# Other places for the numerators' copies and products, an earlier last turn of the maxima, a shorter gate

### What does this kernel compute?

```
x = x + layernorm(attention(layernorm(x)))      # 32 heads of 16, 8 KV heads, rotary, causal softmax, wo
x = x + layernorm(ffn(layernorm(x)))

def ffn(x):                                      # E = 8 experts, R = 16, SCALING = 1, top 2
    result = x @ W_base.T + b_base
    logits = x @ W_gate.T
    probs = softmax(logits)
    top_p, top_i = top_k(probs, 2)
    top_p = top_p / sum(top_p)
    route_w = sum(one_hot(top_i, E) * top_p[..., None], axis=-2)
    h = einsum('bnd,erd->bner', x, A)
    hw = h * route_w[..., None]
    return result + einsum('bner,eor->bno', hw, B) * SCALING
```

### What was edited?

1. ScalarE's copy of the first sequence's numerators (`attn_high_part(0)`) is issued at step 29 instead of 27.
2. GpSimd's subtraction for the low part of sequences 0 and 1 comes at steps 31 and 39 instead of 28 and 36.
3. GpSimd's product for sequence 2 is issued after the last step instead of in step 42, so that the residual of token tile 1 (step 43) stands ahead of it.
4. The last group's maxima are transposed, copied and stacked five steps after its first scores instead of six.
5. The gate takes its maxima from PSUM directly, ScalarE forms the difference of the two largest inside its exponential, and the division by the sum is moved into the last product. A tile's gate has nine operations on VectorE instead of twelve.
6. The norms 0 and 2 no longer form `nmr`, which only norms 1 and 3 read.

```diff
+MAX_STEP = {4 * gi + MAX_LAG - (gi == GROUPS - 1): gi for gi in range(GROUPS)}
...
             for n in range(MAX_LAG, STEPS + 5):
-                for lag, count, what in ((MAX_LAG, GROUPS, stack_max), (PV_LAG + 3, GROUPS, send_out),
+                if n in MAX_STEP:
+                    stack_max(MAX_STEP[n])
+                for lag, count, what in ((PV_LAG + 3, GROUPS, send_out),
...
                 b, r = divmod(n - PV_LAG - 12, 8)
-                if r == 0 and 0 <= b < BATCH - 1:
+                if r == 0 and 0 <= b < BATCH - 2:
                     divide(b)
-                if r == 2 and 0 <= b < BATCH - 2:
+                if r == 5 and 0 <= b < BATCH - 2:
                     attn_low_part(b)
...
+            divide(BATCH - 2)
             for s in range(2, TILES + 5):
                 residuals(s)
...
                 if 0 <= t3 < TILES:
-                    act.wait_ge(gap_ready, t3 + 1)
-                    nc.scalar.activation(gate[:, t3 % 2, 1:2], gate[:, t3 % 2, 0:1], ACT.Exp).then_inc(gexp_ready, 1)
+                    act.wait_ge(top_ready, t3 + 1)
+                    nc.scalar.activation(gate[:, t3 % 2, 1:2], gate[:, t3 % 2, 8:9], ACT.Exp, scale=-1.0,
+                                         bias=gate[:, t3 % 2, 9:10]).then_inc(gexp_ready, 1)
...
-                if n == PV_LAG + 13:
+                if n == PV_LAG + 15:
                     attn_high_part(0)
...
+                if k in (0, 2):
+                    return
                 nc.vector.scalar_tensor_tensor(out=nmr[:, k, t:t + 1], in0=mv[:, k, t, 0:1], scalar=-1.0,
...
-                link(nc.vector.tensor_copy(ga[:, 48:56], logits))
-                link(nc.vector.max(ga[:, 8:16], ga[:, 48:56]))
-                nc.vector.tensor_tensor(ga[:, 0:1], ga[:, 9:10], ga[:, 8:9], ALU.subtract).then_inc(gap_ready, 1)
-                link(nc.vector.max_index(gate_i[:, t % 2, :], ga[:, 8:16], ga[:, 48:56]))
+                nc.vector.max(ga[:, 8:16], logits).then_inc(top_ready, 1)
+                dve.wait_ge(top_ready, t + 1)
+                link(nc.vector.max_index(gate_i[:, t % 2, :], ga[:, 8:16], logits))
                 link(nc.vector.tensor_copy(ga[:, 16:18], gate_i[:, t % 2, 0:2]))
+                nc.vector.tensor_scalar(ga[:, 24:32], iota_sb[:, :], ga[:, 16:17], None, ALU.is_equal)\
+                    .then_inc(first_hot, 1)
...
-                link(nc.vector.tensor_scalar(ga[:, 2:3], ga[:, 1:2], 1.0, None, ALU.add))
-                link(nc.vector.reciprocal(ga[:, 3:4], ga[:, 2:3]))
-                link(nc.vector.tensor_tensor(ga[:, 4:5], ga[:, 1:2], ga[:, 3:4], ALU.mult),
-                     nc.vector.tensor_scalar(ga[:, 24:32], iota_sb[:, :], ga[:, 16:17], ga[:, 3:4],
+                link(nc.vector.tensor_scalar(ga[:, 2:3], ga[:, 1:2], 1.0, None, ALU.add),
+                     nc.vector.tensor_scalar(ga[:, 32:40], iota_sb[:, :], ga[:, 17:18], ga[:, 1:2],
                                              ALU.is_equal, ALU.mult))
-                link(nc.vector.tensor_scalar(ga[:, 32:40], iota_sb[:, :], ga[:, 17:18], ga[:, 4:5],
-                                             ALU.is_equal, ALU.mult))
-                link(nc.vector.tensor_tensor(ga[:, 40:48], ga[:, 24:32], ga[:, 32:40], ALU.add))
+                dve.wait_ge(first_hot, t + 1)
+                link(nc.vector.reciprocal(ga[:, 3:4], ga[:, 2:3]),
+                     nc.vector.tensor_tensor(ga[:, 40:48], ga[:, 24:32], ga[:, 32:40], ALU.add))
...
-                nc.vector.tensor_tensor(hw[:, t % 2, :].rearrange("p (e r) -> p e r", r=RANK),
-                                        down.rearrange("p (e r) -> p e r", r=RANK),
-                                        ga[:, 40:48].unsqueeze(2).broadcast_to([P, EXPERTS, RANK]), ALU.mult)\
-                    .then_inc(hw_ready, 1)
+                nc.vector.scalar_tensor_tensor(out=hw[:, t % 2, :].rearrange("p (e r) -> p e r", r=RANK),
+                                               in0=down.rearrange("p (e r) -> p e r", r=RANK), scalar=ga[:, 3:4],
+                                               in1=ga[:, 40:48].unsqueeze(2).broadcast_to([P, EXPERTS, RANK]),
+                                               op0=ALU.mult, op1=ALU.mult).then_inc(hw_ready, 1)
```

More of the change, by code:

```diff
@@ L239, in build @@
         cat_psum = sem("cat_psum")
-        gap_ready = sem("gap_ready")
+        top_ready = sem("top_ready")
+        first_hot = sem("first_hot")
         gexp_ready = sem("gexp_ready")
@@ L689, in _ @@
                                          scale=float(HEAD_DIM) ** -0.5).then_inc(exp_done, 1)
-                gi, r = divmod(n - MAX_LAG, 4)
-                if r == 0 and 0 <= gi < GROUPS:
+                if n in MAX_STEP:
+                    gi = MAX_STEP[n]
                     act.wait_ge(mt_psum, gi + 1)
@@ L1196, in _ @@
                     project(4, 2 * KC - sum(MATMULS_4[n:]), MATMULS_4[n])
-                gi, r = divmod(n - MAX_LAG, 4)
-                if r == 0 and 0 <= gi < GROUPS:
-                    turn_max(gi, n)
+                if n in MAX_STEP:
+                    turn_max(MAX_STEP[n], n)
                 gi, r = divmod(n - PV_LAG, 4)
```

### What did one profiled run look like?

How to read it: one execution, slowest core, us unless ns; L and a number is a source line. 1 busy time by engine, 2 the same in 40 slices (tenths; PEclk the granted TensorE clock), 3 DMA queues, 4 the chain that set the end, 5 groups by cost and what they waited for, 6 DMA issues and landing times.

```text
span 256.6 us, 3812 instructions
## 1 busy us (share of the span) xinstructions
PE 207.1 (81%) x1292; PEld 125.6 (49%) x1304; DVE 169.8 (66%) x398; ACT 135.3 (53%) x238; POOL 118.6 (46%) x93
## 2 busy tenths in 40 slices
PE   0599999987878799799939994998299888997760
PEld 0575734443444445344414340146289767885640
DVE  1893437769898867678744514155477988898875
ACT  2241603312148779696527766353174585787771
POOL 8100506524377868695257437830555052323031
PEclk9999999999999999999986999599869999999996
DMA  6995079997983066767411230403310001100113
GB/s 167 372 376 213 4 244 211 281 299 153 246 258 68 1 218 157 149 119 184 71 46 28 64 63 28 84 8 86 84 43 0 3 0 41 45 22 19 41 42 124
DMA packets 34067, 29.89 MB, mean 117 GB/s; under 512 B 3968, under 2 KB 29568, under 8 KB 34048
## 3 DMA queue, kind: packets, MB, share of 16 engines
q1 hardware_dynamic: 34048, 29.65, 43.4%
HBM read 17.19 MB, written 10.09 MB: 106 GB/s over the span
## 4 chain that ended last, share of the span: by engine, by line
PE 27%; DVE 19%; DMA 15%; SPq 13%; issue 12%; POOL 7%; ACT 5%; POOLq 1%; ACTq 0%; DVEq 0%
DMA region_b<-q_scr 5%; DMA rden_bc<-r_scr 4%; PE ps L1083 4%; PE ps L1098 3%; PE ps L998 3%; SPq L370 3%; SPq L368 3%; DVE stats L742 3%; POOL attn_t L483 3%; DMA q_scr<-region_c 3%; PE ps L974 3%; PE ps L988 3%; SPq L310 3%; PE ps L1057 2%; PE ps L1146 2%
## 5 line engine op out<-in xcount | busy, mean ns | idle before, releaser
L916 DVE TENSOR_REDUCE nmax<-ps 128x4 f32<-128x1024 f32 x32 | 39.2, 1223 | 16.8 <-PE ps L1057 16.6
L511 POOL TENSOR_SCALAR_AFFINE_SELECT region_a<-region_a 128x1024 f32<-128x1024 f32 x32 | 35.4, 1110 | 23.3 <-ACT region_a L688 22.9
L1083 PE MATMUL ps<-region_b,kst 98*128 98x512 bf16 x96 | 28.8, 404 | 6.6 <-ACT region_a L685 4.6
L688 ACT ACTIVATE region_a<-ps 128x1024 f32<-128x1024 f32 x32 | 32.7, 1022 | 0.7 <-PE ps L1083 0.6
L685 ACT ACTIVATE region_a<-ps 128x512 f32<-128x512 f32 x32 | 19.2, 600 | 21.3 <-PE ps L1083 20.7
L988 PE MATMUL ps<-region_a,region_c 128*128 128x512 f32 x64 | 29.0, 598 | 0.0
L1098 PE MATMUL ps<-region_a,v_aug 128*32 128x512 f32 x192 | 27.2, 641 | 1.9 <-POOL region_a L511 1.9
L913 DVE TENSOR_REDUCE nmax<-ps 128x4 f32<-128x512 f32 x32 | 21.8, 683 | 7.5 <-PE ps L1041 7.2
L553 ACT ACTIVATE std<-mv,eps_sb 128x1 f32<-128x1 f32 x32 | 9.4, 293 | 31.8 <-DVE mv L743 31.8
L547 ACT ACT_TABLE_LOAD x17 | 21.8, 1283 | 1.1 <-PEq L1243 0.8
L1057 PE MATMUL ps<-kst,region_b 96*128 96x128 bf16 x256 | 20.0, 222 | 1.5 <-DVE nmax L916 0.8
(11 more groups left out here) (105 smaller groups left out, 428.5 us busy)
## 6 DMA issues: line engine op xcount, KB each, us to landing
region_b<-q_scr SPq DMA_DIRECT2D x8, 768.0 KB, 6.5
q_scr<-region_c SPq DMA_DIRECT2D x8, 384.0 KB, 3.4
x_sb<-x SPq DMA_DIRECT2D x8, 256.0 KB, 5.9
q_scr<-region_c SPq DMA_DIRECT2D x8, 256.0 KB, 3.3
attn_t<-o_sb SPq DMA_DIRECT2D x32, 64.0 KB, 2.3
rden_bc<-r_scr SPq DMA_DIRECT2D x8, 256.0 KB, 3.2
out<-region_b SPq DMA_DIRECT2D x8, 256.0 KB, 2.0
kst<-k_scr SPq DMA_DIRECT2D x8, 192.0 KB, 3.1
```

The lines of the kernel that those rows point to most:

```text
L511: pool.affine_select(out=blocks, in_=blocks, compare_op=ALU.is_ge, fill=0.0, base=0, pattern=[[0, 2], [0, REP], [1, P]], channel_multiplie ...
L688: nc.scalar.activation(probs[:, u % PRING, 1:3, :], ps[:, 4:6, :], ACT.Exp, scale=float(HEAD_DIM) ** -0.5).then_inc(exp_done, 1)
L916: nc.vector.tensor_reduce(nmax[:, gi % 2, 1, heads], ps[:, 1:3, :].rearrange("p a (r k) -> p r a k", r=REP), AX.XY, ALU.max, negate=True). ...
L1083: last = nc.tensor.matmul(ps[:, 3 + j, :], kst[0:TROWS, slot, k, kt * P:(kt + 1) * P], qst[0:TROWS, slot, k * REP:(k + 1) * REP, qt * P:(q ...
```

### How fast was the old version?

| | us |
|---|---|
| median of 3 runs | 260.05 (258.24 to 263.81) |
| the profiled execution, its own time | 258.29 |
| span of the profile | 256.6 |
| TensorE busy | 207.1 (81%) |
| VectorE busy | 169.8 (66%) |
| ScalarE busy | 135.3 (53%) |
| GpSimd busy | 118.6 (46%) |

### Faster or slower?

New time over old: 0.956, so faster.

The changed kernel takes 248.53 us (median of 4; 245.89 to 250.10) against 259.14 us for the kernel before (median of 4; 257.66 to 263.81). The ratio is 0.956, with a 95% interval of 0.950 to 0.962: faster by 4.4%, or 11.4 us of 258. A kernel's executions fall into a shorter and a longer kind, and a ratio in this document is taken from the shorter ones alone, for the changed kernel those of 245.89 and 247.41 us.

What follows compares the result with a forecast made beforehand. Bound by engines whose head operation waits for the denominators' way through DRAM. Terms 4 + 4.5 + 1 + 0.5 + 4 = 14 us, discounted to 12, gave 248 us, between 243.5 and 253.5 in 8 of 10 cases.

Steps and rivals of the forecast that it cites:

- GpSimd's product behind the residual: Start of the tile pipeline: VectorE idles 5.9 us for tile 1's residual; with the residual ahead, 4.5 us off.
- ScalarE's copy two steps later: Attention steps: the copy's 6.6 us wait for GpSimd's product holds TensorE 4.4 us; two steps later, 4 us off.
- The last maxima a step earlier: Attention steps: the earlier last maxima are worth half a us.
- The gate: Tile pipeline and tail: fewer small products and shorter gates give together some 4 us.
- small products that had lasted until a GpSimd operation ended: Tile pipeline: two small gate products cost 4.0 and 3.2 us in all; perhaps half of that leaves the path.
- The caveat in the forecast: Tile pipeline: only perhaps half the small products' cost goes, since the remaining sum can be caught in the same way.
- three gates: Behind the last output projection VectorE alone sets the pace; three gates, each 0.6 us shorter, give nearly 2 us.
- TensorE's clock: TensorE ran at a reduced granted clock after both gaps; shorter gaps should give back about 1 us.
- discount from 14 to 12 us: Whole kernel: the terms' sum of 14 us is cut to 12, as waits re-form on the same DMA chain.

### Why was the prediction right in its sum, and where its steps were off?

The forecast was 248 us, within 243.5 and 253.5; the kernel took 248.53 us (0.956 of the time before, where 0.954 was forecast). The main cause of the gain is that two waits for the softmax denominators, which come back through DRAM, no longer stand at the head of an engine's order with other work behind them, and that the gate takes less of VectorE's time. Of the three, the largest is the order of GpSimd's product and the residual: with it alone put back the kernel took 252.82 us, against 250.96 us with ScalarE's copy alone put back and 253.21 us with the gate alone put back. By the ratios to the kernel before, which ran beside each (changed kernel 0.956), these are 5.9, 4.9 and 5.0 us of 258; the differences below are of this kind, known to some 2 to 3 us, and the rank of the three is taken from the ratios and lies within that.

- **GpSimd's product behind the residual.** The forecast took off 4.5 us. With the product alone put back the kernel was 5.9 us slower, and VectorE's idle time for the residual of tile 1, 5.91 us before and 0.55 us after, was 5.73 us again. This is the largest part by the ratios, and the mechanism was as forecast. As to size, one execution of each gives 4.6 us: from GpSimd's residual of tile 0 to the end it is 80.7 us with the product put back and 76.1 us in the changed kernel. So it isn't shown that 4.5 us was too low.
- **ScalarE's copy two steps later.** The forecast took off 4 us for TensorE's stop of 4.37 us. With the copy alone put back the kernel was 4.9 us slower and TensorE stopped for 4.84 us. In two kernels with the copy at its new place and no collision of VectorE with GpSimd's product, TensorE had no stop of over 0.6 us there. Right by itself, but it wasn't all that was moved inside the steps. With all places there put back (copy, low parts, last maxima) the kernel was only 2.9 us slower.
- **The low parts' new steps.** The forecast gave them no term, and with the term for the last maxima that is the step that failed. At step 31 GpSimd's subtraction begins 0.1 us ahead of the second operation of VectorE's split of the maxima (their conversion into two bf16 parts), which then takes 2.33 us instead of 0.19 and holds the inversion of the next denominators. With the copy at its old step, moving low parts and last maxima to their new places made the kernel slower by 2.0 us (0.975 against 0.967), and in the traces the spread of those denominators came 3.2 us later (24.48 instead of 21.24 us behind GpSimd's first product). The held split alone isn't the price: with the first low part at step 30 the split wasn't held, and the spread was no earlier (22.4 against 22.5 us) and the kernel no faster. How the loss divides between low parts and last maxima stays open.
- **The last maxima a step earlier, "worth half a us".** Not borne out: with the old place (six steps behind the group's first scores) put back the ratio was 0.957 against 0.956, which can't tell a gain from a loss of this size. The forecast looked only at TensorE's wait for the maxima. It didn't follow the DMA queue, in which the two issues now stand ahead of the spread of the denominators and delay it by 1.3 us (6.93 against 5.65 us from store to spread). TensorE's wait moved from the maxima's DMA (1.81 us, then 0.91 us for the mask behind GpSimd's product) to that mask alone (4.90 us in the changed kernel), so in these two executions the earlier place lost 2.2 us.
- **The gate.** The forecast took off some 4 us, half of them because small products that had lasted until a GpSimd operation ended would be gone. With the old gate and the unused `nmr` put back the kernel was 5.0 us slower, but not for that reason. The time that VectorE's operations lost in this way in the tile pipeline was much the same, 8.7 us with the new gate and 8.9 us with the old one: other small operations are caught instead. The caveat in the forecast ("the remaining sum can be caught in the same way") should have been the term. What is left is length: where nothing is held, the choice takes 0.82 instead of 0.95 us from its first operation to the bias, the weights 0.97 instead of 1.57 us from the sum with a constant to the end of the last product, and `nmr` 0.08 us less, together 0.8 us a tile. Behind the last output projection it is 27.2 us to the end against 29.4 us with the old gate put back, 2.2 us for three gates, where the forecast had nearly 2 us. An even period gives 0.1 to 0.2 us (7.60 and 7.76 against 7.80 and 7.90 us), as TensorE fills 7.50 of its 7.60 us. That the other 2 to 3 us come from the periods where VectorE set the pace is argued and wasn't tested.
- **TensorE's clock.** The forecast took 1 us for the two gaps together. In the slice of 180 to 190 us the mean granted clock (1.00 is the upper level of 2.4 GHz) was 0.68 before, behind a stop of 4.66 us, and is 1.00 after; eight products that took 2.53 us there take 1.45 us at the full clock, so this gap alone gave back about 1 us. Behind the earlier gap the mean of 130 to 150 us was 0.83 before and is 0.91 after in the profiled execution, which still had a stop of 2.56 us there, and 1.00 in the two kernels whose split wasn't held. So 1 us for both may be too little, which no run measured apart. A third fall, at 160 to 170 us, which the forecast didn't name, stayed (0.68 before, 0.66 after), behind a stop that grew from 1.87 to 4.90 us in the profiled execution. The rows of before, and then of after (stretch, length, busy PE, PEld, DVE, ACT, POOL, clock, DMA):

```profile
160.00:170.00 10.00, 9.65 (x40) 3.03 (x41) 2.77 (x5) 4.53 (x5) 6.91 (x6) 0.68 0.27 55
180.00:190.00 10.00, 5.34 (x22) 4.74 (x21) 5.49 (x21) 4.87 (x8) 5.28 (x4) 0.68 0.26 55
...
160.00:170.00 10.00, 8.87 (x37) 2.55 (x38) 2.30 (x5) 4.45 (x5) 7.58 (x6) 0.66 0.23 46
180.00:190.00 10.00, 8.43 (x50) 7.33 (x50) 9.37 (x24) 6.14 (x11) 5.61 (x3) 1.00 0.34 82
```

The three parts sum to 13.8 us (5.9 + 5.0 + 2.9) where the change gave 11.4 us. The intervals allow that. The traces also show some of it: from the residual of tile 1 to the end, the old gate costs 4.9 us with the residual ahead (76.4 against 71.5) and 4.0 us with the product ahead (74.9 against 70.9). The stretches of the traces add up to the change: 5.4 us between the two residuals, 3.4 us behind them, and 2.2 to 3.3 us in the attention steps, by the two kernels with the new places whose split wasn't held; 11 to 12 us in all. The forecast's discount from 14 to 12 us was meant for waits that re-form on the DMA chain, and one did (4.90 us ahead of the product with v). The sum was partly luck: the places inside the steps were taken too high by about 1.6 us (4 + 0.5 against 2.9), the discount of 2 us, put at no step, covered that, and the half of the gate's term that was to come from small products no longer held came from elsewhere.

### What carries over to other kernels?

Look for an operation at the head of an in-order engine that waits for a long way round (here SBUF, DMA queue, DRAM and back), and ask what stands behind it that is ready: letting that pass was worth 5.9 us in one place and 4.9 us in the other (each known to 2 to 3 us), without a single operation saved. When you move an operation, follow two more things than the wait you remove: which operation of the engine that shares its access to memory it will run beside in the new place, and what it now precedes in the DMA queue. And put parts back one at a time and together; one profile of one execution had made me discard the copy's place, for which the timed runs then showed 4.9 us.

### What did the runs show of the hardware?

Some of VectorE's small operations on SBUF are held while a GpSimd operation runs, and end within 0.05 us behind it, whatever their size: 2.33 us for one of 0.19, 2.17 us for one of 0.28, 2.32 us for one of 0.23. In the changed kernel's trace these extra times come to some 15 us from 60 us on, in that of the kernel before to some 8 us. The Trainium skill, page "SBUF — State Buffer", section "SBUF: two separate sides", says that a GpSimd operation and a VectorE operation that is in a mode with two ports, or has two inputs in SBUF while GpSimd's reads SBUF, share a pair of ports as an exclusive lock, and that "the other fully blocks" for the whole instruction of the one that starts first; the traces agree, by these numbers.

Not every operation is held. Within the GpSimd operation from 188.98 to 191.37 us of the kernel before, VectorE ran these, and only the last one lasted until its end:

```profile
189.77 0.12 DVE L836 TENSOR_SCALAR gate<-gate 128x1 f32<-128x1 f32 x1
189.92 0.16 DVE L837 RECIPROCAL gate<-gate 128x1 f32<-128x1 f32 x1
190.12 1.26 DVE L838 TENSOR_TENSOR gate<-gate 128x1 f32<-128x1 f32 x1
```

The product of two SBUF operands was held; the sum with a constant on one element and the reciprocal were not, whereas the comparison on eight elements (L847 of the changed kernel) was. The Trainium skill, page "Advanced Engine Details and Errata", section "VectorE Performance Modes", gives the mode with two ports to copies, casts and tensor-scalar operations from SBUF to SBUF where the outermost dimension above one is even in source and destination, or odd and equal in both; the one element that passes and the eight that are held agree with it. They don't prove it, since the comparison also takes its scalar from SBUF and the sum a constant, and no run separates the two.
